# Handing over from attention to the expert tiles: reordering the last two groups of tokens

## The edit

For group 6, the rows' bias addition (`rows_x`) and the two multiplications and additions that make the rows (`rows_x1`) go from VectorE to GpSimd. VectorE starts the routing of group 6 after it has normalised batch 31, and not before. ScalarE copies the tiles' transposes before it applies the norm of groups 6 and 7. The rank of group 6 stands one step later on TensorE, that of group 7 two steps later (step 7 and not step 5), with the routing, the rows and the tile table on VectorE shifted along. Up to step 8 no square root is taken; then ScalarE takes those of tiles 0 to 3 together, and VectorE finishes tiles 0 and 1 one after the other ahead of tile 2. The buffers of `res`, `mv2`, `sd2` and `rs2` grow from 4 to 6.

```diff
+        RANKED, NORMED = 7, 8
 # GpSimd
             def rest(k):
+                if k == 0:
+                    rows_x(G - 2)
+                    rows_x1(G - 2)
                 if k == 1:
                     norm1_power(G - 1)
 # TensorE
             def ranks(k):
-                if k == 1:
+                if k == 2:
                     pe.wait_ge(S("route_chain"), (G - 3) * ROUTE + RANK_LINK)
                     rank(G - 2, False)
-                if k == 5:
+                if k == RANKED:
                     pe.wait_ge(S("route_chain"), (G - 2) * ROUTE + SUM_LINK)
                     rank(G - 1, True)
 # VectorE
-                if b == 0 and normed:
+                if b == 0 and normed and u < B:
                     norm1_logits(norm)
                     route(norm, range(0, 6))
...
-                if u == B - 1:
-                    rows_x(G - 2)
+                if u == B - GB + 1:
                     first_taken()
             def rest(k):
                 if k == 0:
                     normalise(B - 1)
                     residual_out(B - 3)
                     norm1_stats(B - 3)
-                    route(G - 2, range(6, 12))
+                    norm1_logits(G - 2)
+                    route(G - 2, range(0, 6))
                 if k == 1:
                     residual_out(B - 2)
                     norm1_stats(B - 2)
+                    route(G - 2, range(6, 12))
                 if k == 2:
                     residual_out(B - 1)
                     norm1_stats(B - 1)
                     norm1_variance(G - 1)
                     route(G - 2, range(12, SLOT_LINK))
-                    rows_x1(G - 2)
                 if k == 3:
                     norm1_logits(G - 1)
                     route(G - 2, range(SLOT_LINK, ROUTE))
-                    route(G - 1, range(0, 7))
                 if k == 4:
-                    route(G - 1, range(7, 12))
+                    route(G - 1, range(0, 12))
+                if k == RANKED:
+                    route(G - 1, range(12, SLOT_LINK))
+                    rows_x1(G - 1)
                     rows_x(G - 1)
-                if k == 5:
-                    rows_x1(G - 1)
-                    route(G - 1, range(12, SLOT_LINK))
-                if k == 6:
+                if k == RANKED + 1:
                     last_full()
-                if k == 7:
+                if k == RANKED + 2:
                     tile_ends(LATER)
-                if k == 8:
+                if k == RANKED + 3:
                     tile_rows(FIRST, LATER)
+            def last_tile(last):
+                # reciprocal of the root, then the two operations of the final norm, of one tile
...
             for k in range(SLOTS + LAST):
                 rest(k)
-                last, fresh = k - LAST, k - 4
+                last, fresh = k - LAST if k > NORMED else -1, k - 4
+                if k == NORMED + 1:
+                    for n in range(NORMED + 1 - LAST):
+                        last_tile(n)
 # ScalarE
                 if k == 1:
                     heads_turned(B - 1)
+
+            def later_rest(k):
+                if k == 1:
                     norm1_out(G - 2)
+                if k == 2:
                     gate_exps(G - 2)
-            def later_rest(k):
-                if k == 3:
+                if k == 5:
                     norm1_out(G - 1)
-                if k == 4:
+                if k == 6:
                     gate_exps(G - 1)
...
-                t = k - 5
-                if 0 <= t < SLOTS:
-                    act.wait_ge(S("mv2_ready"), t + 1)
-                    act.activation(sd2[:, t % 4:t % 4 + 1], mv2[:, t % 4, 1:2], ACT.Sqrt, bias=eps_s[:, :])\
-                        .then_inc(S("sd_ready"), 1)
+                for t in range(NORMED - 4) if k == NORMED else (k - 5,) if k > NORMED else ():
+                    if t < SLOTS:
+                        act.wait_ge(S("mv2_ready"), t + 1)
+                        act.activation(sd2[:, t % 6:t % 6 + 1], mv2[:, t % 6, 1:2], ACT.Sqrt, bias=eps_s[:, :])\
+                            .then_inc(S("sd_ready"), 1)
```

More of the change, by code:

```diff
@@ L289, in build @@
         ht_s = Cf(128, 2, FF)
-        res = Cf(128, 4, D)
+        res = Cf(128, 6, D)
         xg2 = Cf(128, 2, D)
@@ L293, in build @@
         st2 = sb("st2", [128, 2, 6])
-        mv2 = sb("mv2", [128, 4, 2])
-        sd2 = sb("sd2", [128, 4])
-        rs2 = sb("rs2", [128, 4])
+        mv2 = sb("mv2", [128, 6, 2])
+        sd2 = sb("sd2", [128, 6])
+        rs2 = sb("rs2", [128, 6])
         eps_s = sb("eps_s", [128, 1])
@@ L1707, in rows_x1 @@
                 dve.wait_ge(S("xn_ready"), p + 1)
-                if p == G - 2:
-                    dve.wait_ge(S("x1g_ready"), p)
-                    dve.wait_ge(S("row_x1"), p)
+                dve.wait_ge(S("x1g_ready"), p)
+                dve.wait_ge(S("row_x1"), p)
                 bc = lambda n: R(n).unsqueeze(1).broadcast_to([128, GB, D])
@@ L1719, in rows_x @@
                 row = rows[:, p % 2, :, D:2 * D]
+                dve.wait_ge(S(early(p, "row_x")), nth(p) - 1)
                 dve.wait_ge(S(f"in_rows{p % 2}"), 16 * (p // 2 + 1))
@@ L1871, in rest @@
                     route(G - 2, range(SLOT_LINK, ROUTE))
-                    route(G - 1, range(0, 7))
                 if k == 4:
-                    route(G - 1, range(7, 12))
+                    route(G - 1, range(0, 12))
+                if k == RANKED:
+                    route(G - 1, range(12, SLOT_LINK))
+                    rows_x1(G - 1)
                     rows_x(G - 1)
-                if k == 5:
-                    rows_x1(G - 1)
-                    route(G - 1, range(12, SLOT_LINK))
-                if k == 6:
+                if k == RANKED + 1:
                     last_full()
-                if k == 7:
+                if k == RANKED + 2:
                     tile_ends(LATER)
-                if k == 8:
+                if k == RANKED + 3:
                     tile_rows(FIRST, LATER)
+            def last_tile(last):
+                dve.wait_ge(S("sd_ready"), last + 1)
+                dve.reciprocal(rs2[:, last % 6:last % 6 + 1], sd2[:, last % 6:last % 6 + 1]).then_inc(S("rs2_ready"), 1)
+                if last >= 2:
+                    dve.wait_ge(S("fin_ready"), last - 1)
+                dve.scalar_tensor_tensor(xg2[:, last % 2, :], res[:, last % 6, :], mv2[:, last % 6, 0:1],
+                                         R("ln2g"), ALU.subtract, ALU.mult).then_inc(S("xg2_ready"), 1)
+                dve.wait_ge(S("xg2_ready"), last + 1)
+                dve.wait_ge(S("rs2_ready"), last + 1)
+                dve.scalar_tensor_tensor(fin[:, last % OUTS, :], xg2[:, last % 2, :], rs2[:, last % 6:last % 6 + 1],
+                                         tile_s[:, last % RING, D:2 * D], ALU.mult, ALU.add)\
+                    .then_inc(S("fin_ready"), 1)
             for k in range(SLOTS + LAST):
                 rest(k)
-                last, fresh = k - LAST, k - 4
+                last, fresh = k - LAST if k > NORMED else -1, k - 4
+                if k == NORMED + 1:
+                    for n in range(NORMED + 1 - LAST):
+                        last_tile(n)
                 starts = 0 <= fresh < SLOTS
@@ L1891, in _ @@
                     dve.wait_ge(S("sd_ready"), last + 1)
-                    dve.reciprocal(rs2[:, last % 4:last % 4 + 1], sd2[:, last % 4:last % 4 + 1])\
+                    dve.reciprocal(rs2[:, last % 6:last % 6 + 1], sd2[:, last % 6:last % 6 + 1])\
                         .then_inc(S("rs2_ready"), 1)
@@ L1896, in _ @@
                     dve.wait_ge(S("y_mm"), fresh + 1)
-                    dve.scalar_tensor_tensor(res[:, fresh % 4, :], YB[fresh % 2],
+                    dve.scalar_tensor_tensor(res[:, fresh % 6, :], YB[fresh % 2],
                                              tile_s[:, fresh % RING, 2 * D:2 * D + 1],
@@ L1901, in _ @@
                 if last >= 0:
-                    dve.scalar_tensor_tensor(xg2[:, last % 2, :], res[:, last % 4, :], mv2[:, last % 4, 0:1],
+                    dve.scalar_tensor_tensor(xg2[:, last % 2, :], res[:, last % 6, :], mv2[:, last % 6, 0:1],
                                              R("ln2g"), ALU.subtract, ALU.mult).then_inc(S("xg2_ready"), 1)
@@ L1905, in _ @@
                     dve.wait_ge(S("res_ready"), fresh + 1)
-                    dve.bn_stats(st2[:, fresh % 2, :], res[:, fresh % 4, :]).then_inc(S("st2_ready"), 1)
+                    dve.bn_stats(st2[:, fresh % 2, :], res[:, fresh % 6, :]).then_inc(S("st2_ready"), 1)
                 if last >= 0:
@@ L1912, in _ @@
                         dve.wait_ge(S(f"sent{last % OUTS}"), turn_of(last - OUTS, OUTS))
-                    dve.scalar_tensor_tensor(fin[:, last % OUTS, :], xg2[:, last % 2, :], rs2[:, last % 4:last % 4 + 1],
+                    dve.scalar_tensor_tensor(fin[:, last % OUTS, :], xg2[:, last % 2, :], rs2[:, last % 6:last % 6 + 1],
```

(2 more changed lines are left out.)

## What the kernel has to compute

```
# B=32 batches, N=128 tokens each, D=128; c = conditioned graph attention over x (4 rounds)
h   = layernorm(c + mha(c), ln1)                    # 16 heads
g   = argmax(softmax(h @ w_group)); e = argmax(softmax(h @ w_expert[g]))
h2  = g_prob * e_prob * (relu(h @ w1[g,e] + b1) @ w2[g,e] + b2)
out = x + layernorm(h + h2, ln2)
```

## Baseline

| | |
|---|---|
| time, median of 3 (lowest, highest) | 576.09 us (574.63, 576.8) |
| the profiled execution | 574.12 us, span 572.3 us |
| PE busy | 506.6 us (89%) |
| DVE busy | 428.3 us (75%) |
| ACT busy | 396.1 us (69%) |
| POOL busy | 288.7 us (50%) |
| granted TensorE clock, mean | 0.978 |

### Its profile

The page is one execution under the profiler, slowest core; times in us unless marked ns, Lnnn a source line. Parts: engine busy times, 40 slices in busy tenths (PEclk is TensorE's granted clock), DMA queues, the critical chain, the costliest instruction groups (busy, mean ns, idle before and its releaser), DMA issues. The chain is left out here.

```text
span 572.3 us, 14386 instructions
## 1 busy us (share of the span) xinstructions
PE 506.6 (89%) x4673; PEld 337.7 (59%) x4673; DVE 428.3 (75%) x1165; ACT 396.1 (69%) x1109; POOL 288.7 (50%) x511
## 2 busy tenths in 40 slices
PE   5886799999999999999889999899999778779990
PEld 4664466666666666665345565555555545568880
DVE  3696988888888888876554677868677877897882
ACT  4446578888777788887567677676677646568990
POOL 0584772222222222111153455868677656379884
PEclk9998999999999999999999999999999989899996
DMA  8600899999999000000100000010123002425520
GB/s 346 276 3 1 219 291 281 280 279 284 277 277 275 15 0 0 1 2 0 38 1 2 2 2 2 30 38 31 47 74 134 29 30 80 128 90 151 138 83 11
DMA packets 48534, 60.76 MB, mean 106 GB/s; under 512 B 2488, under 2 KB 45509, under 8 KB 47574
## 3 DMA queue, kind: packets, MB, share of 16 engines
q1 hardware_dynamic: 45686, 53.59, 33.8%
q0 software_dynamic: 2784, 6.37, 3.1%
HBM read 18.30 MB, written 42.10 MB: 106 GB/s over the span
## 5 line engine op out<-in xcount | busy, mean ns | idle before, releaser
L1565 DVE TENSOR_REDUCE nm<-SC 128x8 f32<-128x1024 f32 x64 | 75.3, 1218 | 29.2 <-PE SC L1074 28.5
L1462 DVE TENSOR_REDUCE room_w<-SC 128x512 f32<-128x2048 f32 x32 | 73.3, 2290 | 14.1 <-PE SC L926 14.1
L2079 ACT ACTIVATE room_p<-ST 128x1024 f32<-128x1024 f32 x64 | 62.1, 1021 | 22.2 <-PE ST L1092 22.2
L600 POOL TENSOR_TENSOR spread<-parts,units 128x48 bf16<-128x48 bf16 x32 | 8.9, 277 | 122.5 <-DVE parts L1452 122.5
L1985 ACT ACTIVATE room_w<-room_w,shift 128x128 f32<-128x128 f32 x128 | 49.7, 390 | 16.8 <-DVE shift L1469 16.8
L1976 ACT ACTIVATE room_w<-ST,cv 128x128 f32<-128x128 f32 x128 | 36.5, 367 | 15.6 <-PE ST L941 15.6
L941 PEld LDWEIGHTS ST<-room_w 128*128 128x128 f32 x256 | 33.0, 191 | 16.9 <-issue 16.2
L797 POOL DMA_INDIRECT out<-room_v,id_r x39 | 39.5, 1013 | 6.9 <-issue 5.8
L1994 ACT ACTIVATE room_w<-room_w,inv 128x128 f32<-128x128 f32 x128 | 41.0, 409 | 2.4 <-DVE inv L1474 2.4
L895 PE MATMUL ST<-room_w 128*128 128x136 f32 x256 | 36.3, 286 | 6.7 <-ACT turned L2002 5.3
L636 POOL TENSOR_TENSOR ctx_t<-room_w 128x512 f32<-128x512 f32 x24 | 30.5, 1272 | 21.2 <-PE SC L926 21.2
(11 more groups left out here) (297 smaller groups left out, 1382.9 us busy)
## 6 DMA issues: line engine op xcount, KB each, us to landing
sorted_rows<-w SPq DMA_DIRECT2D x8, 4290.0 KB, 40.8
room_v<-sorted_rows SPq DMA_DIRECT2D x39, 130.0 KB, 2.1
x_t<-xT SPq DMA_DIRECT2D x2, 1024.0 KB, 8.2
ctx_t<-adj SPq DMA_DIRECT2D x1, 2048.0 KB, 16.9
room_w<-x SPq DMA_DIRECT2D x8, 256.0 KB, 3.0
room_w<-mask SPq DMA_DIRECT2D x1, 1536.0 KB
w<-weights SPq DMA_DIRECT2D x1, 1228.0 KB, 8.6
x_t<-w SPq DMA_DIRECT2D x1, 1032.0 KB, 6.2
```

The source lines that it names most:

```text
L1462: dve.tensor_reduce(logit[:, :, :], SC[:, :, :].rearrange("p b (i m) -> p b m i", i=TYPES), AX_X, ALU.max)\
L1565: dve.tensor_reduce(nm[:, v % 2, 2 * PER_R * pair:2 * PER_R * (pair + 1)], SC[:, 2 * pair:2 * pair + 2, :].rearrange("p r (i n) -> p (r i) ...
L2079: act.activation(ex[:, v % 2, 2 * pair:2 * pair + 2, :], ST[:, 2 * pair:2 * pair + 2, :], ACT.Exp)\
```

## Timing with the edit

The kernel now needs 1.1% more time.

The changed kernel takes 582.36 us (median of 10) beside 576.48 us for the kernel before on the same chip: ratio 1.0106, 95% interval 1.0079 to 1.0133.

What follows compares the result with a forecast made beforehand. VectorE was taken to bound the passage and GpSimd's stores to limit the gain: 2.4 us at most, 1.9 us after later group 7 scatters. The sum was 1.1 us less, 576.09 to 575.0 us, range 572.8 to 577.2 us.

Steps and rivals of the forecast that it cites:

- The account up to the second layer of tile 8: VectorE's path up to the second layer of tile 8, at 517.43 us before: about 1 us less.
- The work taken off VectorE: Passage: two operations of 0.69 us leave VectorE's path, about 1.4 us.
- The wait of 1.06 us for TensorE: Passage: batch 31 normalised earlier should remove most of this wait of 1.06 us.
- the tiles would get under way sooner: Passage, where the tile pipeline waits for VectorE: about 1.4 us off its path and batch 31 normalised earlier.
- the scatters of group 6 start some 2 us earlier: GpSimd: scatters of group 6 some 2 us earlier, through less VectorE work and most of a TensorE wait removed.
- the scatters of group 7 start 0.5 us later: GpSimd: scatters of group 7, from 506.09 us before, some 0.5 us later because their rows come last; at most 1.9 us left.
- about 1 us was expected: VectorE's wait for the rank of group 7, which sits two steps later: about 1 us.
- The tiles finished alone: VectorE: tiles 0 and 1 finished alone cost some 1 to 1.5 us more than interleaved.
- The way to the slow side: Tile table about 4 us later, tile 13 loaded late, TensorE stands still, clock falls: 579.2 us; slower by over 0.5%: 0.08.
- GpSimd's stores cap the gain: End of kernel: 38 store intervals of 1.33 us from 512.25 us end at 562.8 us, so at most 2.4 us gained.

## Review

### Why the prediction was wrong

The forecast was 575.0 us, 572.8 to 577.2; the kernel takes 582.4 us, 1.1% more than before. By kind of step:

- **What it put at nothing is the main cause.** The sum of the prediction has no term for it. The change also moves `first_taken`, seven small VectorE operations that prepare the tile table, from the iteration of batch 31 to that of batch 29. At the new place they stand ahead of reading a residual out of PSUM, for which TensorE is already waiting. They hold VectorE 2.3 us, 1.0 us of it because one of them runs against a wide GpSimd operation (1.17 us for a 128x8 operation that takes 0.17 otherwise). TensorE's wait grows from 1.19 to 3.39 us, its granted clock falls to 1.2 GHz, and the scores behind it take 2.09 us and not 1.14: 3.5 us in all at this place. With them there, the clock also stays low for longer among the tiles, 19 us and not 6 in the profiled executions. With these operations alone put back to batch 31 the changed kernel took 576.37 us, ratio to before 1.0020 (0.9992 to 1.0047) in place of 1.0106; at batch 30, where VectorE has idle time, the ratio was 0.9998 (0.9972 to 1.0024). Moved alone in the kernel before, they cost 1.8 us (1.0032, interval 1.0007 to 1.0056). The prediction looked at the trace from 488 us on, and this happens at 482 us. TensorE before, then VectorE and TensorE after:

```profile
480.54 1.14 PE L1087 MATMUL ST<-room_v,room_w 32*128 32x512 f32 x8 [1.19 <-DVE room_w L1590]
```

```profile
482.25 1.17 DVE L1793 TENSOR_SCALAR upto_first<-cum 128x8 f32<-128x8 f32 x1
...
485.46 2.09 PE L1091 MATMUL ST<-room_v,room_w 32*128 32x512 f32 x8 [3.39 <-DVE room_w L1594]
```

- **The account up to the second layer of tile 8, about 1 us less, was near for the stretch that it looked at**: from batch 31's exponentials it takes 35.12 us, 35.45 before, 0.3 us less. The loss lies ahead of it (3.5 us from batch 30's exponentials to batch 31's) and behind it (4.3 us from the second layer of tile 8 to that of tile 16, at the lower clock).
- **The work taken off VectorE was counted too low.** Three operations of 0.69 us go to GpSimd and not two, 2.1 us and not 1.4 (VectorE has 1162 instructions and not 1165, GpSimd 514 and not 511); the third stood at 485.92 us. The wait of 1.06 us for TensorE is gone, as forecast.
- **That the tiles would get under way sooner was right.** From the transpose of tile 0 to the second layer of tile 0 it takes 5.78 us, 7.93 before: 2.15 us less. Ahead of that, 0.9 us between batch 31's exponentials and tile 0 is regained too.
- **That the scatters of group 6 start some 2 us earlier came out near, in part by another cause.** Counted from batch 31's exponentials they start 1.9 us earlier (17.13 us behind them before, 15.22 us after), but the moved seven operations are part of that: with them put back it is 1.3 us (15.82). Counted from the transpose of tile 0 (489.59 us before, 494.76 us after) it is 1.0 us (9.5 us before, 8.5 us after). The row operations take 1.27 us each on GpSimd and not 0.69, and the second of them held up a VectorE cast of 128x4 for 1.00 us, which takes 0.17 us otherwise.
- **That the scatters of group 7 start 0.5 us later was far off.** They started 6.21 us after GpSimd was free, while VectorE waited 2.33 us for the rank, where about 1 us was expected. With the clock at its full level there the wait was 0.85 us (the seven operations put back) and 0.86 us (fillers in TensorE's waits), so the rest is the lower clock. GpSimd, the stores' engine, in the changed kernel:

```profile
507.36 0.97 POOL L702 DMA_INDIRECT sorted_rows<-room_w,slot_i  x1 [0.30 <-issue]
508.33 0.31 POOL L690 COPY room_w<-id_s 128x1 int32<-128x1 int32 x2
514.85 1.18 POOL L702 DMA_INDIRECT sorted_rows<-room_w,slot_i  x1 [6.21 <-DVE room_w L1725]
...
521.32 0.98 POOL L801 DMA_INDIRECT out<-room_v,id_r  x1 [0.75 <-POOL id_r L795]
...
575.30 0.97 POOL L801 DMA_INDIRECT out<-room_v,id_r  x1 [0.30 <-issue]
```

  Counted from the transpose of tile 0, the first scatter of group 7 comes 20.1 us behind it, 16.5 before: 3.6 us later. In the two kernels with the clock full there it comes 18.2 us behind, so 1.7 us are the later rank and 1.9 us the clock. With the rank, rows and table alone put back to their old steps, the ratio fell from 1.0106 to 1.0061, 2.6 us.
- **The tiles finished alone were miscounted**: three, and they take 2.1 us of VectorE (518.19 to 520.32 us) ahead of the residual of tile 5, where 1 to 1.5 us was taken for two. TensorE waits 2.45 us for that residual.
- **The way to the slow side had a right end and a wrong cause.** A loss through a later table and a tile 13 that comes too late was named, with a falling clock behind it, at 579.2 us. The table was 5.3 us later counted from the transpose of tile 0 (522.54 against 512.09 us), but TensorE did not wait for tile 13: at 528.55 us it transposed it without a wait. The clock fell behind waits on VectorE. With fillers in two of them it stayed at 2.4 GHz through the tile steps of the profiled execution, and the time of ten fell by 1.6 us (ratio 1.0078, interval 1.0051 to 1.0105) only, a difference that the noise nearly covers.
- **That GpSimd's stores cap the gain was right, the size of the cap was not.** The prediction took 1.33 us a store, and so 2.4 us as the most that can be gained. The stores took 1.39 us each before (52.97 us for 38 intervals) and 1.37 us at best (52.04 us, with both parts back); with that pace the same first store leaves 0.9 us. With both parts back, TensorE's last second layer started 1.55 us earlier than in the kernel before and the last store 0.23 us earlier; ratio 1.0004 (0.9973 to 1.0035).

The seven operations are the larger part of the loss and the rank the smaller, and the parts do not add: putting back `first_taken` gives 5.0 us, the rank 2.6 us, both together 5.9 us (1.0106 to 1.0004). One cap on the sum is the stores. The 1.1 us less that was forecast, a ratio of 0.998, lie within the interval of the kernel with both put back (0.9973 to 1.0035), so for the rest of the change they are neither shown nor excluded. What stays open is why the clock is low for longer among the tiles when `first_taken` stands at batch 29: the recorded means of the changed kernel are 0.963 to 0.968 in all 12 runs, and 0.969 to 0.978 in the 10 runs with it alone put back. The order of work in the tile steps is the same in both. That the time at which the waits come matters is a guess; no run moved that alone.

### What to carry to other kernels

Read each moved line of a diff at its new place, small ones too: ask who waits for the operation behind it there, not only how long it is. Seven operations of 0.06 to 0.24 us cost 5 us of the kernel at one place and nothing measurable one batch later, in the engine's idle time. And before pricing a faster passage, count what the last engine in the chain needs by itself: here 39 stores, 1.37 us from one to the next on average, left the last store 0.23 us earlier where TensorE's last second layer was 1.55 us earlier.

### What the runs showed of the hardware

Small VectorE operations wait while GpSimd works on wide operands. In the changed kernel GpSimd's operations at batch 29 were these:

```profile
479.50 1.29 POOL L683 TENSOR_TENSOR room_w<-room_w,rowv 128x512 f32<-128x512 f32 x1
480.87 1.30 POOL L686 TENSOR_TENSOR room_w<-room_w,rowv 128x512 f32<-128x512 f32 x1
482.13 1.26 POOL L676 TENSOR_TENSOR room_w<-room_w,rowv 128x512 f32<-128x512 f32 x1
```

Three VectorE operations of the same stretch, which take 0.16 to 0.17 us elsewhere:

```profile
478.75 2.07 DVE L1676 SCALAR_TENSOR_TENSOR ev<-de,sm 128x4 f32<-128x4 f32 x1
...
481.08 1.11 DVE L1681 SCALAR_TENSOR_TENSOR nd<-de 128x4 f32<-128x4 f32 x1
...
482.25 1.17 DVE L1793 TENSOR_SCALAR upto_first<-cum 128x8 f32<-128x8 f32 x1
```

They end at 480.82, 482.19 and 483.42 us, each within 0.03 us of the end of one of GpSimd's (480.79, 482.17, 483.39). Those that read PSUM kept their length under such an operation, as in the kernel before:

```profile
479.85 0.29 DVE L1580 TENSOR_TENSOR room_w<-SC,rden 128x128 f32<-128x128 f32 x1
```

```profile
479.58 1.27 POOL L675 TENSOR_TENSOR room_w<-room_w,rowv 128x512 f32<-128x512 f32 x1
```

The Trainium skill, on the page "SBUF — State Buffer", section "SBUF: two separate sides", states that VectorE and GpSimd share one pair of ports as an exclusive lock held for a whole instruction, taken by a GpSimd operation or by a VectorE operation that is in a two-port mode or has two SBUF inputs (the latter only against a GpSimd operation that reads SBUF), and that the one that starts later blocks until the other has finished. The trace agrees for the second and third: they start under a GpSimd operation and end with it, whatever their own size of 4 or 8 elements a partition. The first started 0.75 us ahead of the wide operation with which it ended, while GpSimd was on a scatter (478.41 to 479.46 us); whether the scatter held it is not shown.

Waits of TensorE of 3.39, 2.25 and 2.45 us were followed, in the changed kernel, by the lower of the two clock levels: for about 3 us from 485.4 us on (0.51 of full clock; the scores and the two groups of matmuls behind them took 1.4 us longer), from 506 to 515 us (0.50) and from 523 to 533 us (0.51). In the profiled execution with fillers in the two later waits the clock kept its full level behind them and was low behind the first, which was the same 3.39 us. The length of the wait alone does not decide it: with `first_taken` put back to batch 31, a wait of 2.22 us at 502 us was followed by the full clock (1.00 from 497 to 514 us), and one of 2.66 us at 515 us by the lower one (0.50 from 515 to 521.3 us).
